# New order tables for four engines, and another sequence of waits in an eight-core kernel of six residual layers

## The diff under test

The tables of TensorE, ScalarE, VectorE and GpSimd are replaced by others. They hold the same steps, each once. In TensorE's, eight of the small filler groups of idle.5 (three matmuls each) that stood between steps of the first L0_ffn call now stand ahead of norm.0. Along the whole kernel, steps of neighbouring stages are interleaved otherwise; in VectorE's table a high part of a block now often stands ahead of the low part of the block before. At two dozen places a step that waits on several semaphores names them in another sequence; the set of waits is the same. The diff is cut: of each table the beginning is shown, of two the end too, and six of the steps whose waits are swapped.

```diff
 TENSOR_ORDER = in_order("""
-    idle.5:0 norm.0:0 norm.1:0 idle.5:1-2 route.0:0 route.1:0 up0.0:0-1 idle.5:3-5 up0.0:2 route.0:1 idle.5:6 up0.0:3
-    spread0.0:0 up0.0:4 idle.5:7 up0.0:5-6 idle.5:8 up0.0:7 down0.0:0 up0.0:8-10 up0.1:0 route.1:1 down0.0:1-2
-    up0.1:1 spread0.1:0 up0.1:2 down0.0:3 up0.1:3-4 down0.0:4-5 up0.1:5 end0.0:0 turn.0:0 idle.5:9 up0.1:6-8
-    idle.5:10-11 turn.0:1 norm.2:0 down0.1:0 up0.1:9-10 scan.0:0-3 down0.1:1 scan.0:4-5 down0.1:2-3 scan.0:6-7
-    down0.1:4-5 scan.0:8-9 end0.1:0 scan.0:10 idle.0:0 idle.6:0 scan.0:11 norm.3:0 scan.0:12-13 scan.1:0-1 scan.0:14
-    scan.1:2-3 idle.0:1 scan.1:4 scan.0:15 scan.1:5-6 idle.6:1 scan.0:16 idle.0:2 scan.1:7 idle.6:2 scan.1:8
-    scan.0:17 scan.1:9-10 idle.0:3 idle.6:3 idle.0:4 norm.4:0 scan.1:11-12 up0.2:0 idle.6:4 scan.1:13 up0.2:1
-    route.2:0 scan.1:14 up0.2:2 scan.1:15 up0.2:3-4 idle.0:5 idle.6:5 idle.0:6 scan.1:16 idle.6:6 idle.0:7 route.2:1
...
-    down1.0:7 up1.0:11 norm.7:0 down1.0:8 sum1.0:2 up1.0:12 down1.0:9 up1.0:13 route.5:0 sum1.0:3 down1.0:10-12
-    up1.0:14-15 down1.0:13 up1.1:0-1 down1.0:14 sum1.0:4 up1.1:2-3 down1.0:15 down1.1:0 sum1.0:5 up1.1:4 down1.1:1
-    sum1.0:6 up1.1:5-6 sum1.0:7 down1.1:2-3 sum1.1:0 up1.1:7 norm.8:0 up1.1:8 down1.1:4-5 fire.0:0 up1.1:9 down1.1:6
-    fire.0:1 up1.1:10 sum1.1:1 up1.1:11 down1.1:7 up1.1:12 down1.1:8-9 sum1.1:2 up1.1:13 down1.1:10 sum1.1:3 up1.1:14
-    down1.1:11 up1.1:15 sum1.1:4 down1.1:12-13 sum1.1:5 down1.1:14-15 sum1.1:6-7 look.0:0 norm.9:0 fire.1:0 idle.1:0
-    fire.1:1 idle.1:1 idle.2:0-3 look.0:1-7 idle.2:4 look.0:8-9 idle.3:0-4 idle.4:0-1 norm.10:0 idle.4:2 up1.2:0-1
-    route.6:0 up1.2:2-3 down1.2:0 up1.2:4-5 down1.2:1 up1.2:6 down1.2:2-3 up1.2:7-8 sum1.2:0 down1.2:4-5 up1.2:9-10
-    sum1.2:1 down1.2:6 up1.2:11 down1.2:7 up1.2:12 sum1.2:2 down1.2:8-9 sum1.2:3 up1.2:13 down1.2:10 up1.2:14-15
-    sum1.2:4 down1.2:11-13 sum1.2:5 down1.2:14-15 sum1.2:6-7""")
+    idle.5:0-8 norm.0:0 idle.5:9-10 norm.1:0 route.0:0 route.1:0 up0.0:0-1 idle.5:11 up0.0:2-3 route.0:1 up0.0:4-6
+    spread0.0:0 route.1:1 up0.0:7-10 up0.1:0 down0.0:0 up0.1:1-2 down0.0:1 up0.1:3 down0.0:2-3 spread0.1:0 up0.1:4
+    down0.0:4-5 up0.1:5 end0.0:0 turn.0:0 up0.1:6-7 turn.0:1 down0.1:0 up0.1:8-9 norm.2:0 up0.1:10 scan.0:0-2 down0.1:1
+    scan.0:3-4 down0.1:2 scan.0:5 down0.1:3 scan.0:6 down0.1:4 scan.0:7 down0.1:5 scan.0:8 end0.1:0 scan.0:9-10
+    idle.0:0 scan.0:11 norm.3:0 idle.6:0 scan.0:12-13 scan.1:0-1 scan.0:14 scan.1:2 idle.0:1 scan.1:3-4 scan.0:15
+    scan.1:5-6 idle.6:1 idle.0:2 scan.0:16 scan.1:7-8 scan.0:17 scan.1:9-10 idle.6:2 idle.0:3 idle.6:3 scan.1:11
+    idle.0:4 idle.6:4 norm.4:0 scan.1:12-13 idle.0:5 up0.2:0 scan.1:14 up0.2:1 route.2:0 scan.1:15 up0.2:2 idle.6:5
+    up0.2:3 scan.1:16 idle.0:6 up0.2:4 route.2:1 scan.1:17 up0.2:5 idle.6:6 up0.2:6 idle.0:7 up0.2:7 idle.6:7 idle.0:8
...
+    down1.0:2 up1.0:7 norm.7:0 up1.0:8 down1.0:3 up1.0:9-10 down1.0:4 up1.0:11 sum1.0:0 down1.0:5 up1.0:12 sum1.0:1
+    down1.0:6 up1.0:13-14 down1.0:7 sum1.0:2 route.5:0 down1.0:8-9 up1.0:15 up1.1:0 down1.0:10-11 sum1.0:3 down1.0:12
+    up1.1:1-2 sum1.0:4 down1.0:13-14 up1.1:3 down1.0:15 sum1.0:5 up1.1:4 down1.1:0 sum1.0:6 up1.1:5-6 down1.1:1 up1.1:7
+    sum1.0:7 down1.1:2 up1.1:8 down1.1:3 norm.8:0 down1.1:4 sum1.1:0 up1.1:9 down1.1:5-6 sum1.1:1 up1.1:10 fire.0:0-1
+    sum1.1:2 up1.1:11 down1.1:7-8 up1.1:12 sum1.1:3 up1.1:13 down1.1:9-11 up1.1:14 sum1.1:4 up1.1:15 down1.1:12-13
+    sum1.1:5 down1.1:14-15 sum1.1:6-7 look.0:0 norm.9:0 fire.1:0-1 idle.1:0-1 idle.2:0-4 look.0:1-9 idle.3:0-4
+    idle.4:0-1 norm.10:0 idle.4:2 up1.2:0-1 route.6:0 up1.2:2-3 down1.2:0 up1.2:4-5 down1.2:1 up1.2:6-7 down1.2:2-3
+    sum1.2:0 down1.2:4 up1.2:8 down1.2:5 up1.2:9 sum1.2:1 down1.2:6 up1.2:10-11 sum1.2:2 down1.2:7-9 up1.2:12 sum1.2:3
+    up1.2:13 down1.2:10 sum1.2:4 up1.2:14 down1.2:11 up1.2:15 down1.2:12-13 sum1.2:5 down1.2:14-15 sum1.2:6-7""")
 SCALAR_ORDER = in_order("""
-    norm.0:0 split0.0:0 norm.1:0 split0.0:1-2 up0.0:0 route.0:0 up0.0:1 split0.0:3 onehot.0:0 split0.0:4 route.0:1
-    up0.0:2-3 split0.0:5-6 down0.0:0 up0.0:4-5 down0.0:1 turn.0:0 up0.0:6-7 down0.0:2 up0.0:8-9 route.1:0 down0.0:3
-    split1.0:0 up0.0:10 up0.1:0 route.1:1 split1.0:1 down0.0:4-5 up0.1:1 split1.0:2 up0.1:2 split1.0:3 up0.1:3-4
...
+    norm.0:0 split0.0:0 norm.1:0 split0.0:1-2 route.1:0 route.0:0 up0.0:0-1 split0.0:3 onehot.0:0 split0.0:4 up0.0:2
+    split0.0:5 up0.0:3 route.0:1 up0.0:4-5 split0.0:6 up0.0:6-8 down0.0:0 up0.0:9 route.1:1 split1.0:0 up0.0:10
+    split1.0:1 up0.1:0 down0.0:1-2 up0.1:1 down0.0:3-4 up0.1:2 turn.0:0 up0.1:3 down0.0:5 split1.0:2-3 down0.1:0
...
 VECTOR_ORDER = in_order("""
-    norm.0:0-1 norm.1:0-1 norm.0:2 norm.1:2 wgate.0:0-1 norm.0:3 split0.0:0 norm.1:3 route.0:0-2 split0.0:1 route.1:0
-    route.0:3 route.1:1-2 up0.0:0 route.0:4-5 up0.0:1 route.0:6-8 route.1:3-4 split0.0:2 route.0:9 up0.0:2-3
-    down0.0:0-1 split0.0:3 up0.0:4-5 down0.0:2-3 up0.0:6-7 down0.0:4 route.1:5-6 up0.0:8-9 route.1:7-8 down0.0:5-6
-    up0.0:10 down0.0:7 route.1:9 up0.1:0-1 down0.1:0 up0.1:2 down0.0:8 up0.1:3-4 down0.1:1 turn.0:0 end0.0:0
-    norm.2:0-1 up0.1:5 down0.1:2 up0.1:6 norm.2:2 up0.1:7-8 down0.1:3 turn.0:1-2 norm.2:3 up0.1:9 down0.1:4 up0.1:10
...
-    down1.1:21-22 sum1.1:4 down1.1:23-24 sum1.1:5 own.0:0 fire.0:4 sum1.1:6 fire.0:5 sum1.1:7 norm.9:0-1 fire.0:6
-    fire.1:0-6 look.0:0 own.0:1 look.0:1-5 norm.10:0-3 down1.2:0-2 route.6:0-1 down1.2:3 route.6:2-3 down1.2:4-5
-    route.6:4 down1.2:6-9 route.6:5-6 down1.2:10 route.6:7-8 sum1.2:0 down1.2:11-14 sum1.2:1 down1.2:15 sum1.2:2
-    down1.2:16-18 sum1.2:3 down1.2:19-20 sum1.2:4 down1.2:21-24 sum1.2:5-7""")
+    wgate.0:0 norm.0:0-1 norm.1:0 wgate.0:1 norm.1:1 norm.0:2 norm.1:2 norm.0:3 norm.1:3 route.0:0 split0.0:0-1
+    route.0:1-4 route.1:0-6 up0.0:0 route.0:5 up0.0:1 route.1:7 split0.0:2 route.0:6-8 up0.0:2-3 route.0:9 up0.0:4-5
+    route.1:8 split0.0:3 up0.0:6 down0.0:0 up0.0:7 down0.0:1 up0.0:8-9 down0.0:3 up0.0:10 down0.0:4 up0.1:0 down0.0:2
+    up0.1:1 down0.0:6-7 down0.0:5 route.1:9 up0.1:2-3 down0.0:8 down0.1:0-1 turn.0:0 up0.1:4-5 end0.0:0 norm.2:0-1
+    down0.1:2 up0.1:6-7 down0.1:3 norm.2:2 up0.1:8 turn.0:1-2 norm.2:3 up0.1:9-10 down0.1:4-5 scan.0:0-3 score.0:0
...
+    sum1.1:1 down1.1:14 down1.1:13 sum1.1:2 fire.0:0-1 down1.1:15 down1.1:17 down1.1:16 sum1.1:3 down1.1:18 down1.1:20
+    down1.1:19 sum1.1:4 down1.1:21-24 sum1.1:5 fire.0:2-3 sum1.1:6 fire.0:4 sum1.1:7 norm.9:0-1 fire.0:5 fire.1:0-1
+    fire.0:6 fire.1:2-6 own.0:0 look.0:0-1 own.0:1 look.0:2-5 norm.10:0-3 down1.2:0-2 route.6:0-2 down1.2:3 down1.2:5
+    route.6:3-6 down1.2:4 route.6:7 down1.2:6-7 route.6:8 down1.2:8 sum1.2:0 down1.2:9 down1.2:11 down1.2:10 sum1.2:1
+    down1.2:12 down1.2:14 down1.2:13 sum1.2:2 down1.2:15 down1.2:17 down1.2:16 sum1.2:3 down1.2:18-20 sum1.2:4
+    down1.2:21-24 sum1.2:5-7""")
 GPSIMD_ORDER = in_order("""
-    turn.0:0 norm.0:0 norm.1:0 split0.0:0-1 down0.0:0 split0.0:2 down0.0:1 split1.0:0-2 down0.0:2 split1.0:3-8
-    turn.0:1 norm.2:0 down0.1:0-3 split1.0:9 down0.1:4-5 split1.0:10-11 norm.3:0 split1.0:12-13 scan.0:0 norm.4:0
...
+    norm.0:0 norm.1:0 turn.0:0 split0.0:0-2 down0.0:0 split1.0:0-2 down0.0:1-2 split1.0:3-6 down0.1:0 norm.2:0
+    down0.1:1 out.0:0 turn.0:1 down0.1:2-5 norm.3:0 scan.0:0 split1.0:7-8 norm.4:0 out.0:1 split1.0:9-15 scan.1:0
...
@@ -1147,9 +1146,9 @@
 
         def up0_vector(dve, i, t):
             n, G = H0 * i + t, G0 * i + t // 2
+            dve.wait_ge(f_silu, n + 1)
             if G >= HIDS:
                 wait_low0(dve, G - HIDS)
-            dve.wait_ge(f_silu, n + 1)
             nc.vector.tensor_tensor(half_of(hid[:, G % HIDS, :], t % 2), half_of(UP[n % 2], 1), s_buf[:, n % 2, :],
                                     ALU.mult).then_inc(f_hp, 1)
 
...
@@ -1184,8 +1183,8 @@
 
         def down0_scalar(act, i, g):
             G, w = G0 * i + g, width(g)
+            act.wait_ge(f_h, G + 1)
             need(act, f_down, G + 1 - RING)
-            act.wait_ge(f_h, G + 1)
             nc.scalar.activation(h_hi[:, G % RING, 0:w], hid[:, G % HIDS, 0:w], ACT.Copy).then_inc(f_hi, 1)
 
...
@@ -1264,11 +1263,11 @@
 
         def up1_scalar(act, j, g):
             G = G1 * j + g
+            act.wait_ge(m_up, G + 1)
             if G >= HIDS:
                 wait_low(act, G - HIDS)
             else:
                 wait_low0(act, G0 * CALLS0 - HIDS + G)
-            act.wait_ge(m_up, G + 1)
             for k in range(2):
                 t = 2 * g + k
                 nc.scalar.activation(half_of(hid[:, G % HIDS, :], k), half_of(UP[G % 2], k), ACT.Silu,
...
@@ -1278,11 +1277,11 @@
             g = DOWN1_V[k][0]
             G = G1 * j + g
             if DOWN1_V[k][1] == "hi":
+                dve.wait_ge(m_silu, 2 * (G + 1))
                 if G < RING:
                     dve.wait_ge(f_down, G0 * CALLS0)
                 else:
                     dve.wait_ge(m_down, G + 1 - RING)
```

(55 more changed lines are left out.)

47 lines of the change are left out of this document (30 added, 17 removed).

## What the kernel has to compute

```python
x = x + 0.5 * L0_ffn(layernorm(x))      # 8 experts, top 2, width 176, gated by silu
x = x + L0_attn(layernorm(x))           # gated linear attention: a scan over 512 tokens
x = x + 0.5 * L0_ffn(layernorm(x))
x = x + 0.5 * L1_ffn(layernorm(x))      # 8 experts, top 2, width 512, silu
x = x + L1_attn(layernorm(x))           # spikes (x >= 0), 16 heads, distance bias
x = x + 0.5 * L1_ffn(layernorm(x))
```

## Where the time went without the edit

| what | us |
| --- | --- |
| time, median of 3 (lowest, highest) | 203.37 (202.49, 203.51) |
| profiled execution: span of its slowest core (lowest of the 8 cores) | 199.3 (198.5) |
| TensorE busy, in the span | 188.7 (95%) |
| VectorE busy | 162.9 (82%) |
| ScalarE busy | 111.9 (56%) |
| GpSimd busy | 106.3 (53%) |
| fillers on TensorE, 209 of them | 28.5 |
| granted TensorE clock, mean of the cores | 0.995 to 1.000 |

### One profiled run, no edit

The page is one execution under the profiler, slowest core; times in us unless marked ns, Lnnn a source line. Parts: engine busy times, 40 slices in busy tenths (PEclk is TensorE's granted clock), DMA queues, the critical chain, the costliest instruction groups (busy, mean ns, idle before and its releaser), DMA issues.

```text
span 199.3 us, 4445 instructions; the slowest of 8 cores (198.5 to 199.3 us)
## 1 busy us (share of the span) xinstructions
PE 188.7 (95%) x1536; PEld 174.0 (87%) x1536; DVE 162.9 (82%) x469; ACT 111.9 (56%) x298; POOL 106.3 (53%) x117
## 2 busy tenths in 40 slices
...
DMA packets 5383, 9.14 MB, mean 46 GB/s; under 512 B 754, under 2 KB 2162, under 8 KB 5362
## 3 DMA queue, kind: packets, MB, share of 16 engines
...
## 4 chain that ended last, share of the span: by engine, by line
PE 79%; DVE 10%; DMA 4%; issue 2%; ACT 2%; POOL 1%; SPq 1%; DVEq 0%
PE bank L412 74%; DMA gw<-in_w 4%; PE bank L1331 3%; DVE hid L1183 2%; DVE hid L1153 2%; DVE stats L502 1%; PE bank L560 1%; POOL w_lo L1391 1%; ACT s_buf L1146 1%; DVE x_own L1343 0%; DVE spk L972 0%; PE bank L620 0%; SPq L1521 0%; SPq L1519 0%; DVE gw L1457 0%
## 5 line engine op out<-in xcount | busy, mean ns | idle before, releaser
L412 PE MATMUL bank<-xT_hi,w_hi 128*128 128x256 f32 x184 | 55.7, 303 | 2.2 <-DVE hid L1153 1.8
L412 PE MATMUL bank<-xT_lo,w_hi 128*128 128x256 f32 x184 | 51.7, 281 | 0.0
L412 PE MATMUL bank<-xT_hi,w_lo 128*128 128x256 f32 x184 | 51.6, 280 | 0.0
L1274 ACT ACTIVATE hid<-bank,cols 128x256 f32<-128x256 f32 x96 | 39.0, 475 | 16.0 <-PE bank L412 15.8
L1296 POOL TENSOR_TENSOR h_lo<-hid,h_hi 128x512 fp32r<-128x512 f32 x21 | 27.9, 1330 | 32.5 <-DVE h_hi L1286 32.5
L412 PE MATMUL bank<-h_hi,w_hi 128*128 128x256 f32 x140 | 41.0, 293 | 0.7 <-issue 0.7
L412 PE MATMUL bank<-h_hi,w_lo 128*128 128x256 f32 x140 | 39.4, 281 | 0.0
L412 PE MATMUL bank<-h_lo,w_hi 128*128 128x256 f32 x140 | 39.3, 281 | 0.0
L412 PEld LDWEIGHTS bank<-xT_hi,w_hi 128*128 128x128 f32 x184 | 34.7, 188 | 5.1 <-DVE hid L1153 3.4
L412 PEld LDWEIGHTS bank<-xT_hi,w_lo 128*128 128x128 f32 x184 | 34.8, 189 | 0.3
L412 PEld LDWEIGHTS bank<-xT_lo,w_hi 128*128 128x128 f32 x184 | 34.6, 188 | 0.0
...
## 6 DMA issues: line engine op xcount, KB each, us to landing
...
```

The costliest lines, as they stand in the source:

```text
L412: return nc.tensor.matmul(dst, lhsT, rhs, start=start, stop=stop)
L1274: nc.scalar.activation(half_of(hid[:, G % HIDS, :], k), half_of(UP[G % 2], k), ACT.Silu, bias=cols[:, t:t + 1]).then_inc(m_silu, 1)
```

## Timing with the edit

New time over old: 1.0147, so slower.

| | us |
| --- | --- |
| before, median (lowest, highest) | 202.93 (201.25, 203.51) |
| after, median (lowest, highest) | 205.01 (204.89, 205.13) |
| ratio after / before | 1.0147, 95% interval 1.0103 to 1.0192 |
| span of the profiled execution, slowest core | 203.2 (before 199.3) |

In some executions, whatever the kernel, the cores of one die show a lower granted clock and the time is some per cent longer; the ratios leave those out, and a ratio need not be the quotient of the two medians (here 1.010), which come from four executions each.

The account below looks back on a forecast made before the run. TensorE was taken to bound nearly the whole span. Fillers' 1.2 us delay minus 2.0 us returned gave -0.8 us; with the swapped waits' few tenths lost, -0.6 us remained: 202.7 us, range 200.7 to 204.9.

Parts of the forecast that it names:

- its account of the start of the kernel: Up to about 25 us: moved fillers delay transposes and routing, then TensorE time returns; net -0.8 us.
- Its term for the fillers: Kernel start: up0.0:2 starts 1.2 us later, some 2.0 of 3.1 us come back behind it, net -0.8 us.
- TensorE bounds the kernel, and only its idle time can be won.: Nearly whole span: TensorE busy 188.68 us; winnable are part of 10.6 us idle and fillers standing where it would wait.
- 24 fillers moved ahead of the transposes: Kernel start: 24 fillers take 3.1 us, 1.1 us in the present wait, about 2.0 us delaying transposes and routing.
- VectorE is busy 4.7 of 5 us from 15 to 25 us: 15 to 25 us: VectorE nearly full, so only some 2.0 of the fillers' 3.1 us come back.
- The swapped waits: Mostly on ScalarE and VectorE, behind a full TensorE: 0 at best and a few tenths of a us lost.
- From 35 us on I count nothing.: 35 to 150 us: under 2 us of TensorE idle time; last call's order almost unchanged; counted as nothing.
- The strongest way to the other side, 204.8 us: 15 to 25 us: VectorE gets rows 2 us late, can't catch up, no filler time returns; slower had chance 0.30.

## Looking back

### Why the prediction was wrong: a small step was held by GpSimd, and the clock fell behind it

The step of the prediction that failed is its account of the start of the kernel: it had terms for the moved fillers and the swapped waits, and none for the new order of VectorE's steps, so the hold of a small step and the fall of the clock behind it stood at nothing. They were worth 2.9 us. Its term for the fillers was wrong as well: of the 2.0 us that it let come back, some 0.4 us did.

The main cause of the loss is the order of four steps on VectorE. In the kernel after, the three small routing steps `picks`, `leaned` and `gates` stand behind a 0.96 us subtraction. So `gates` comes 0.14 us after the start of a 2.34 us GpSimd subtraction, and, with both of its inputs in SBUF, is held to its end: 2.25 us and not 0.20 us. TensorE, whose next step in its fixed order is the turn of the gates, stands still for 2.39 us. With the three small steps alone put ahead of the large one, the kernel after took 201.87 us, a ratio to before of 1.0003 where the change had 1.0147: 1.4% or 2.9 us from exchanging neighbours. Conversely, the large step put ahead of the three in the kernel before (two small steps of the second routing went along) made that kernel 2.8% slower (207.31 us), and within one execution of it the four cores where `gates` was held took 202.3 to 204.7 us and the four where it was not took 199.3 to 200.2 us.

Point by point:

- **TensorE bounds the kernel, and only its idle time can be won.** Right as a reading of before (TensorE busy for 30.00 of 30 us between 90 and 120 us), but half a statement. TensorE's busy time is not fixed: it rose from 188.68 to 190.90 us with the same matmuls, as the granted clock fell to its lower level for some 3 us behind the wait of 2.39 us. For that time matmuls came every 0.21 us and not every 0.12 us. Seven of eight cores lost clock (0.988 to 0.992); the eighth, with a wait of 2.41 us, kept it. From its first transposes to its end this core took 193.3 us, the seven others 194.1 to 194.3 us, and the cores of the kernel with the small steps put first 190.9 to 191.3 us. So the held step costs 2.0 to 2.4 us and the fall of the clock 0.8 to 1.0 us on top. The Trainium skill, page "TensorE: Matmul & The Clock Gate", section "HAM oscillation — how this bites in real kernels", tells of matmuls that run at half clock after a stretch of waiting; the trace agrees on seven of the eight cores (on the slowest, a granted clock of 0.50 from 21 to 24 us).
- **24 fillers moved ahead of the transposes: 2.0 us later there, 1.2 us later at the third tile of weights, 2.0 us back, net -0.8 us.** The direction of the delay was right, its size was short and the gain was wrong. I priced a filler at 0.129 us from a group of nine; the 24 added ones took 3.9 to 4.0 us (47 in 8.08 or 8.19 us against 23 in 4.18 us), 0.16 to 0.17 us each. With the fillers moved alone, the transposes of the slowest core came 2.6 us later and the third tile 1.9 us later (14.20 against 12.35 us), and the kernel of before became 1.4 us slower (202.93 us, ratio 1.0068). As means of the eight cores the lateness was 2.2 us at the transposes, 1.8 us at the third tile and 1.4 us at the last matmul: some 0.4 us came back behind the third tile and not 2.0 us. Many of these fillers had stood in front of a wait for VectorE, where taking them out only makes the wait longer (0.73 us at 19.9 us and 0.99 us at 24.9 us; the longest two before were 0.59 us at 17.7 us and 0.79 us at 22.6 us). Among the tables of the change the fillers mattered less: put back there, with nothing else changed, they took the ratio from 1.0147 to 1.0135, within the noise.
- **VectorE is busy 4.7 of 5 us from 15 to 25 us, so it limits what comes back.** The number is right and the reading too coarse. The busy time of VectorE holds the time in which an instruction is held. In the very trace of before, `picks` (128x32) takes 0.73 us and ends at 22.22 us, with GpSimd's instruction beside it ending at 22.16 us. Elsewhere in that trace it takes 0.18 us:

```profile
12.19 0.18 DVE L664 TENSOR_TENSOR picks<-consts,place 128x32 f32<-128x32 f32 x1
...
21.49 0.73 DVE L664 TENSOR_TENSOR picks<-consts,place 128x32 f32<-128x32 f32 x1
```

- **The swapped waits: 0 at best, a few tenths lost.** Wrong in sign. With them alone the kernel took 200.11 us, 0.6% less than before (interval 0.3 to 0.9%). (A slip in the sum: 203.37 - 0.6 is 202.8 us and not 202.7.)
- **From 35 us on I count nothing.** Perhaps too short, and not shown. With the small steps put first and the fillers back, the rest of the change came out even with before (0.9989, interval 0.9957 to 1.0020), although the swapped waits in it were worth 0.6% by themselves, and TensorE had 1.25 us of new idle time between 90 and 120 us. If the parts add up, the later orders cost 0.5% by this run; by the run with the small steps first and the fillers still moved (1.0003) they cost nothing. They were not run alone.
- **The strongest way to the other side, 204.8 us**, had VectorE full, unable to make up 2 us, and nothing coming back from the fillers. The time was nearly met (205.01 us), but by luck: in the kernel before, moving the fillers cost only 1.4 us, and with the fillers back in place the kernel after still took 204.15 us, as `gates` was still held on seven of eight cores.

What stays open is why the new sequence of waits gains 0.6%. TensorE's idle time is 0.4 us and its busy time 0.6 us less in that run. The gain lies in two stretches, 0.5 us each, on every core: between about 79 and 96 us, and in the stretch with the spike layer, between about 115 and 168 us. Which of the two dozen swaps makes it was not tried. Open too is why one core of eight kept its clock through the same 2.4 us of waiting, and why the fillers cost 0.7% in the tables of before and almost nothing in those of the change.
